# Per-batch norm, transposes and routing logits of the first feed-forward moved into the first attention's pipeline

## The diff under test

Each batch's layer norm statistics, norm, transposes and routing logits are done two batches later inside the steps of `attention0` (statistics in step 0, norm in 1, transposes at the end of 2, the split in 3, logits at the end of 3, their copy in 4), in the PSUM bank `bq`, which holds the projected queries otherwise. The 16th batch is done inside the first steps of `sparse_ffn`, where GpSimd also computes the normed rows for the scatter. The five pieces of the shared expert's weights are loaded when the last projection is through, and split in the drain steps 2 to 6. The gate's weights are split ahead of the attention. The call of `normalise` for this layer is gone; the second layer's stays. In `sparse_ffn` the routing's first operations run in later steps. The memory of the attention's weights is shared with the feed-forward's in one tensor, and `wo_stage` lies in `xT`. Two batches, not one, stand ahead of the hardware loop.

```diff
-            for g in range(G):
-                step(0, g, lambda lag, g=g: g >= lag, True)
-            with eng.Fori(1, B - 1) as b:
+            for b in range(2):
+                for g in range(G):
+                    step(b, g, lambda lag, n=b * G + g: n >= lag, True)
+            with eng.Fori(2, B - 1) as b:
                 for g in range(G):
                     step(b, g, lambda lag: True, True)
             for g in range(G):
...
 
+        def finished(b):
+
+            return not isinstance(b, int) or b >= 2
+
+        def next_weights(b, g):
+
+            if not isinstance(b, int) or b < B:
+                return ()
+            return range(len(feed["chunks"]))[g - 2:g - 1] if g >= 2 else ()
+
+        def staged(q):
+
+            ring = len(feed["stage"])
+            return feed["stage"][q % ring][:, 0:feed["chunks"][q][0].shape[-1]], fw_loaded[q % ring], 16 * (q // ring + 1)
+
         def late_groups(b, g):
 
...
+            sp.wait_ge(k_projected, B * G)
+            for q, (src, _, _) in enumerate(feed["chunks"]):
+                into, sem, _ = staged(q)
+                reach(sp, fw_low, q - len(feed["stage"]) + 1)
+                sp.dma_start(into, src).then_inc(sem, 16)
 
...
+
+            def f_turn(f, more):
+                pe.wait_ge(q_taken, n_of(f + 2, 3) if more else B * G)
+                pe.wait_ge(f_normed, f + 1)
+                for k in range(KT):
+                    done = nc.tensor.transpose(bq[:, k, :], fxn[:, k * P:(k + 1) * P], ident)
+                done.then_inc(f_turned, 1)
+
+            def f_project(f, more):
+                pe.wait_ge(q_taken, n_of(f + 2, 4) if more else B * G)
+                pe.wait_ge(f_low, f + 1)
+                terms = [(k, a, c) for k in range(KT) for a, c in ((0, 0), (0, 1), (1, 0))]
+                for j, (k, a, c) in enumerate(terms):
+                    done = nc.tensor.matmul(bq[:, 0, 0:NL], xT[a][:, k, f, :], feed["gate_w"][c][:, k, :],
+                                            start=(j == 0), stop=(j == len(terms) - 1))
+                done.then_inc(f_logits, 1)
 
...
                 reach(pe, q_taken, n)
+                if finished(b) and g == 3:
+                    pe.wait_ge(f_low, b - 1)
+                if finished(b) and g == 4:
+                    pe.wait_ge(f_taken, b - 1)
                 for j in range(2):
                     for a in range(KT * 2):
...
                     turn_qk(b, g - 2)
+                if finished(b) and g == 2:
+                    f_turn(b - 2, live(0))
+                if finished(b) and g == 3:
+                    f_project(b - 2, live(0))
 
...
+                dve.sem_inc(waited, 1)
+                nc.vector.bn_stats(fst[:], x[:, b, :]).then_inc(f_stats, 1)
+
+            def f_aggregate(f):
+                dve.wait_ge(f_stats, f + 1)
+                dve.sem_inc(waited, 1)
+                nc.vector.bn_aggr(feed["mv"][:], fst[:]).then_inc(f_moments, 1)
+
+            def f_norm(f):
+                dve.wait_ge(f_rs, f + 1)
+                nc.vector.scalar_tensor_tensor(out=fxn[:], in0=x[:, f, :], scalar=feed["mv"][:, 0:1],
+                                               in1=feed["rs"][:, f].unsqueeze(1).broadcast_to([P, D]), op0=ALU.subtract,
+                                               op1=ALU.mult).then_inc(f_normed, 1)
+
+            def f_take_low(f):
+                dve.wait_ge(f_high, f + 1)
+                nc.vector.tensor_tensor(xT[1][:, :, f, :], bq[:, 0:2, :], xT[0][:, :, f, :],
+                                        ALU.subtract).then_inc(f_low, 1)
+
+            def split_next(b, g):
+                for q in next_weights(b, g):
+                    w, sem, count = staged(q)
+                    dve.wait_ge(fw_high, q + 1)
+                    dve.wait_ge(sem, count)
+                    nc.vector.scalar_tensor_tensor(out=feed["chunks"][q][2], in0=w, scalar=WS, in1=feed["chunks"][q][1],
+                                                   op0=ALU.mult, op1=ALU.subtract).then_inc(fw_low, 1)
 
             def step(b, g, live, more):
...
+                if finished(b) and g == 3:
+                    f_take_low(b - 2)
...
+                if finished(b) and g == 1:
+                    f_norm(b - 2)
                 if more and g == 3:
                     x_first_norm(b + 1)
...
             x_first_norm(0)
...
 
+            def f_scale(f):
+                pool.wait_ge(f_moments, f + 1)
+                nc.gpsimd.tensor_tensor(fve[:], feed["mv"][:, 1:2], r["eps"][:, 0:1], ALU.add).then_inc(f_ve, 1)
+                nc.gpsimd.tensor_tensor(feed["mean"][:, f].unsqueeze(1), feed["mv"][:, 0:1], r["nth"][:, 0:1], ALU.mult)
+                pool.wait_ge(f_ve, f + 1)
+                nc.gpsimd.tensor_tensor(feed["rs"][:, f].unsqueeze(1), fve[:], r["half"][:, 0:1], ALU.pow).then_inc(f_rs, 1)
...
                     scales(b, g - 1)
+                if finished(b) and g == 0:
...
+
+            def f_take_high(f):
+                act.wait_ge(f_turned, f + 1)
+                nc.scalar.activation(xT[0][:, :, f, :], bq[:, 0:2, :], ACT.Copy).then_inc(f_high, 1)
+
+            def f_take_logits(f):
+                act.wait_ge(f_logits, f + 1)
+                nc.scalar.activation(feed["logit"][:, f, :], bq[:, 0, 0:NL], ACT.Copy, scale=1.0 / WS).then_inc(f_taken, 1)
+
+            def split_next(b, g):
+                for q in next_weights(b, g):
+                    w, sem, count = staged(q)
+                    act.wait_ge(sem, count)
+                    nc.scalar.activation(feed["chunks"][q][1], w, ACT.Copy, scale=WS).then_inc(fw_high, 1)
 
...
             def step(b, g, live, more):
+                if finished(b) and g == 3:
+                    f_take_high(b - 2)
+                if finished(b) and g == 4:
...
 
...
+            def turn_last():
+
+                pe.wait_ge(s["xn_r"], 1)
+                for k in range(KT):
+                    done = nc.tensor.transpose(bh[1][:, k * P:(k + 1) * P], xn[:, B - 1, k * P:(k + 1) * P], ident)
+                done.then_inc(s["last_turned"], 1)
+
+            def project_last():
+                pe.wait_ge(s["last_low"], 1)
+                terms = [(k, a, c) for k in range(KT) for a, c in ((0, 0), (0, 1), (1, 0))]
+                for j, (k, a, c) in enumerate(terms):
+                    done = nc.tensor.matmul(br[:, 1, 0:NL], xT[a][:, k, B - 1, :], gw[c][:, k, :],
+                                            start=(j == 0), stop=(j == len(terms) - 1))
+                done.then_inc(s["last_logits"], 1)
...
+                if n == 0:
+                    turn_last()
+                if n == 1:
+                    project_last()
                 if n >= 2:
                     down_tile(n - 2)
-                if n == 4:
+                if n == 5:
                     rank()
...
+                if n == 0:
+                    act.wait_ge(s["last_turned"], 1)
+                    nc.scalar.activation(xT[0][:, :, B - 1, :], bh[1].rearrange("p (k s) -> p k s", k=KT),
+                                         ACT.Copy).then_inc(s["last_high"], 1)
                 if n == 1:
+                    act.wait_ge(s["last_logits"], 1)
+                    nc.scalar.activation(logit[:, B - 1, :], br[:, 1, 0:NL], ACT.Copy,
+                                         scale=1.0 / WS).then_inc(s["logits_r"], 1)
+                if n == 2:
                     act.wait_ge(s["shifted_r"], 1)
                     nc.scalar.activation(ex[:, :, 0:E], shifted[:, :, 0:E], ACT.Exp)
...
+            def take_last_low():
+                dve.wait_ge(s["last_high"], 1)
+                nc.vector.tensor_tensor(xT[1][:, :, B - 1, :], bh[1].rearrange("p (k s) -> p k s", k=KT),
+                                        xT[0][:, :, B - 1, :], ALU.subtract).then_inc(s["last_low"], 1)
...
+                if c == 0:
+                    dve.wait_ge(s["xn_r"], B)
...
+                if n == 0:
+                    take_last_low()
+                if n == 2:
+                    shift()
+                if n == 3:
                     scores()
-                if n == 2:
                     find_best()
-                if n == 3:
+                if n == 4:
                     pick()
-                if n == 4:
                     shares()
                 if n == 5:
                     place()
...
+            last = slice(B - 1, B)
+            nc.gpsimd.tensor_tensor(mean[:, last], mv[:, 0:1], r["nth"][:, 0:1], ALU.mult)
+            nc.gpsimd.tensor_tensor(rs[:, last], mv[:, 1:2], r["eps"][:, 0:1], ALU.add).then_inc(s["last_ve"], 1)
+            pool.wait_ge(s["last_ve"], 1)
+            nc.gpsimd.tensor_tensor(rs[:, last], rs[:, last], r["half"][:, 0:1], ALU.pow).then_inc(s["last_rs"], 1)
+            pool.wait_ge(s["last_rs"], 1)
+            pool.sem_inc(s["waited"], 1)
+            for b in range(-1, B - 1):
+                b %= B
```

(115 more changed lines are left out.)

92 lines of the change are left out of this document (28 added, 64 removed).

## The program it belongs to

```
LN(x) = (x - mean) / sqrt(var + 1e-5)
x += tanh(g_xattn[0]) * attention_fp8(LN(x), ctx)    # 8 groups, self and cross attention, 16 batches of 128 rows x 256
h = LN(x)                                            # the first feed-forward, 2048 rows in all
probs = softmax(h @ gate_w.T)                        # 16 experts
w, idx = top_k(probs, 4); w = w / w.sum()
shared = (silu(h @ Sg.T) * (h @ Su.T)) @ Sd.T * sigmoid(h @ shared_gate_vec.T)
routed = sum over the 4 picks of w * expert(h)       # inner width 176
x += tanh(g_ffn[0]) * (shared + routed)
x += tanh(g_xattn[1]) * attention_alibi(LN(x), ctx)
x += tanh(g_ffn[1]) * moe(LN(x))                     # 8 experts, top 2
```

## Where the time went without the edit

| | us |
|---|---|
| median of 3 runs | 1711.41 (1707.94 to 1721.1) |
| the profiled execution: its time | 1711.55 |
| the profiled execution: its span | 1709.8 |
| PE busy | 1506.5 (88%) |
| DVE busy | 1269.7 (74%) |
| ACT busy | 1034.7 (61%) |
| POOL busy | 826.5 (48%) |

### One profiled run, no edit

One profiled execution on the slowest core, in us unless ns is written; L12 is line 12 of the kernel. 1 busy time (PEld: TensorE's weight loads), 2 busy tenths in 40 slices (PEclk: granted clock), 3 DMA queues, 4 the chain that ended last, 5 costly groups with the idle time before them and its releaser, 6 DMA issues. The chain is left out here.

```text
span 1709.8 us, 40170 instructions
## 1 busy us (share of the span) xinstructions
PE 1506.5 (88%) x11666; PEld 1165.9 (68%) x11666; DVE 1269.7 (74%) x4601; ACT 1034.7 (61%) x3244; POOL 826.5 (48%) x1254
## 2 busy tenths in 40 slices
PE   0589999999999999999578879995799997799998
PEld 0479888988888888899444457774466665355554
DVE  5589999999999999999677546664777774544544
ACT  4578888778888888878443435553466664222222
POOL 0666666666666676666306744443655562000000
PEclk9999999999999999999879889998899997699999
DMA  7494300000000000000114634443221100000000
GB/s 297 150 227 109 68 0 0 0 0 0 0 0 0 0 0 0 0 0 1 49 35 130 204 111 123 124 127 124 92 63 60 59 27 3 1 13 1 13 12 12
DMA packets 75227, 95.58 MB, mean 56 GB/s; under 512 B 32139, under 2 KB 60299, under 8 KB 73607
## 3 DMA queue, kind: packets, MB, share of 16 engines
q1 hardware_dynamic: 68278, 75.53, 15.2%
q0 software_dynamic: 6864, 19.01, 3.0%
HBM read 62.74 MB, written 40.43 MB: 60 GB/s over the span
## 5 line engine op out<-in xcount | busy, mean ns | idle before, releaser
L665 ACT ACTIVATE prob<-bS,ntop 128x128 f32<-128x128 f32 x512 | 186.2, 419 | 4.6 <-DVE ntop L474 4.4
L569 POOL TENSOR_TENSOR rs<-ve,half 128x6 f32<-128x6 f32 x128 | 176.8, 1381 | 0.0
L649 ACT COPY pT<-bP 128x512 f32<-128x512 f32 x128 | 75.6, 591 | 144.6 <-PE bP L331 144.6
L577 POOL TENSOR_SCALAR kv<-kv,rs,nb 128x128 f32<-128x128 f32 x256 | 149.6, 590 | 27.5 <-POOL nb L572 27.5
L451 DVE SCALAR_TENSOR_TENSOR qn<-qn,mv,rs 128x128 f32<-128x128 f32 x512 | 156.4, 366 | 6.6 <-POOL rs L569 5.1
L322 PE MATMUL bS<-kT,qT 128*128 128x128 f32 x1024 | 137.9, 278 | 10.8 <-ACT prob L665 10.8
L298 PE MATMUL bq<-w,xq 128*128 128x256 f16 x1024 | 135.3, 276 | 6.7 <-DVE xq L423 6.7
L636 ACT ACTIVATE qT<-bqT,vecs 128x256 f32<-128x256 f32 x256 | 134.6, 594 | 2.3 <-PE bqT L282 2.2
L322 PEld LDWEIGHTS bS<-kT,qT 128*128 128x128 f32 x1024 | 125.7, 193 | 14.0 <-issue 12.7
L339 PE MATMUL bO<-pT,kv 128*128 128x256 f32 x512 | 132.6, 382 | 1.6 <-ACT pT L649 1.6
L356 PE MATMUL bY<-wproj,catq 128*128 128x256 f16 x1024 | 132.7, 273 | 0.8 <-DVE catq L494 0.8
(11 more groups left out here) (296 smaller groups left out, 4315.4 us busy)
## 6 DMA issues: line engine op xcount, KB each, us to landing
f_xblk<-by_slot SPq DMA_DIRECT2D x79, 132.0 KB, 2.1
by_slot<-zeros SPq DMA_DIRECT2D x1, 10112.0 KB, 35.7
l_back<-by_pick SPq DMA_DIRECT2D x16, 512.0 KB, 3.5
f_wstage<-by_expert SPq DMA_DIRECT2D x16, 480.0 KB, 3.5
l_piece<-in_f_w SPq DMA_DIRECT2D x16, 312.0 KB, 2.8
wo_stage<-in_wproj SPq DMA_DIRECT2D x8, 512.0 KB, 4.4
by_expert<-in_f_w SPq DMA_DIRECT2D x18, 128.0 KB, 2.8
x<-in_x SPq DMA_DIRECT2D x1, 2048.0 KB, 8.5
```

Of the source, the lines that this page charges most:

```text
L569: nc.gpsimd.tensor_tensor(rs[:, t, :], ve[:], r["half"][:, 0:6], ALU.pow).then_inc(rs_ready, 1)
L577: done = nc.gpsimd.tensor_scalar(key, key, rs[:, t, 4 + j:5 + j], nb[:, t, j:j + 1], ALU.mult, ALU.add)
L665: done = nc.scalar.activation(prob[:, t, h, :], bS[:, h, :], ACT.Exp, bias=ntop[:, t, h:h + 1], accum_out=total[:, t, h:h + 1])
```

## Forecast, written ahead of the run

With TensorE 97.5% and VectorE 95% busy in the first attention, added work was taken to be hardly hidden, its order mattering more. Kernel before, stage, clock, batches, splitting, routing: 1711 - 27 - 3 + 30 + 4 + 3 = 1718 us, range 1697 to 1742.

## Measured

Change in run time: +1.1%.

| | before | after |
|---|---|---|
| median, us | 1712.09 (10 runs, 1707.94 to 1721.1) | 1730.52 (10 runs, 1726.94 to 1732.83) |
| ratio to before | | 1.0106, 95% interval 1.0089 to 1.0122 |
| span of the profiled execution, us | 1709.8 | 1727.4 |

A forecast was written before the change was run, and what follows sets the result against it.

The forecast's parts named there:

- likeliest case: Whole kernel: time within 1% of the kernel before, chance 0.50.
- the next (slower by over 1%, 0.33): Whole kernel: slower by over 1%, chance 0.33; faster by over 1% had 0.17.
- The stage that goes: Between attention and feed-forward: the stage from 848.12 to 875.45 us is removed, 27 us on the path.
- The stage's idle gaps: Feed-forward's start: the gaps dropped the clock (0.73 in its first 6 us); starting right behind attention saves about 3 us.
- The waits for the bank: Attention loop, TensorE: transposes wait for ScalarE's copy of bq, 0.5 us, and as much again before the logits, each batch.
- the work 0.6: Attention loop, TensorE: two added transposes and six small matmuls, some 0.6 us in each batch.
- VectorE's lag: Attention loop: VectorE waits for ScalarE's late copy of the high part ahead of its row maximum; 0.4 us each batch.
- the way to slower: Attention loop: VectorE can't catch up its 2.5 us wait, the lag reaches TensorE every batch; 48 us in all, 1736 us.
- the 3.2 feared: Attention loop: cost in us of each batch if VectorE's lag reaches TensorE in every batch, 48 us in all.
- Splitting the shared weights in the last steps: Attention's last steps: splitting five chunks, in a chain short of work rather than engines, costs 4 us.
- Routing that starts later: Feed-forward: routing starts two steps later and the scatter hangs on it, costing 3 us.

## Afterwards

### Why the prediction was right, and which of its steps were not

The prediction said 1718 us, no change that matters, from 1697 to 1742; measured were 1730.5 us, a ratio of 1.0106 to the kernel before. So the range held, and the outcome lies at the border between its likeliest case (within 1%, 0.50) and the next (slower by over 1%, 0.33). The main cause of the outcome is new waits in the first attention's fixed orders, not new work. Each batch of the loop became 2.07 us longer. With the transposes and the logits of the feed-forward put into another PSUM bank, at places where ScalarE had long read it, and VectorE's subtraction behind its statistics, all of the work still in the loop, a batch was only 0.44 us longer than before, and the kernel took 1705.4 us, 0.3% less than before and 23 us less than the changed one. The same change, ordered so, is a small gain.

- *The stage that goes saves 27 us.* Right but for 1.6 us. Measured 25.4: between the attention's last addition and the feed-forward's first matmul lay 33.0 us and lie 7.6.
- *The stage's idle gaps dropped the clock; it stays up without them and saves 3 us more.* This step failed, and nothing was saved. In the kernel before, the granted clock had fallen from 1.00 to 0.50 in the 6 us behind the attention's end, while semaphores were cleared and ahead of the stage that goes. That idle time stays, TensorE does nothing for 7.6 us, and the clock again fell to 0.50, the lower of the two levels (1.2 GHz). In the feed-forward's first 6 us it was 0.73 and is 0.53. The Trainium skill, "TensorE: Matmul & The Clock Gate", section "What's actually happening", says that "the default state is throttled, and activity releases the throttle"; the windows agree (0.50 in the idle time, 1.00 from 893 us on, with TensorE busy). And the routed blocks start when the scattered rows have come: TensorE waited 10.6 us for them (10.0 before), so a faster TensorE ahead of that need not have helped.
- *The waits for the bank cost twice 0.5 us, the work 0.6, VectorE's lag 0.4, together 2 us for each batch, 30 in all.* The total came out (2.07; the attention ends 36.8 us later, of which 7.7 are the splitting of weights, so 29.1), and so did the two waits as the trace shows them, 0.64 and 0.66 us. The division was wrong, so the total's closeness is in part luck. The work is worth 0.44. The stall ahead of the logits, with neither the other stall nor VectorE's wait, made the batch 1.66 us longer, so 1.2 more than the work. VectorE's wait for ScalarE, with neither stall, made it 2.33 longer, 1.9 more than the work. The costs don't add: 0.44, 1.2 and 1.9 are 3.5 already, and the changed kernel, which has one stall more, is at 2.07. With VectorE's wait in place the removal of a TensorE stall of 0.66 us gave back 0.14. By itself VectorE's lag was the largest term, not the smallest; but no run had both stalls without it, and it was a wait of 2.3 us in that kernel and is 1.81 in the changed one. What was named as the way to slower, a lag that reaches TensorE in every batch, is what the chip does (28 us in the kernel with that wait alone). In the changed kernel its price isn't paid on top of the stalls', so the batch stayed at 2.07 instead of the 3.2 feared.
- *Splitting the shared weights in the last steps costs 4 us.* Mis-sized: without it the attention ended 7.7 us earlier and the kernel took 8 us less. The engines have idle time there, but for three of the five pieces those of both ScalarE and VectorE, about 1.06 and 1.23 us each, stand in the chain from exponents to reciprocal.
- *Routing that starts later costs 3 us, since the scatter hangs on it.* Right in kind, mis-sized: from the feed-forward's first matmul to the row numbers it is 38.7 us instead of 32.5, 6.2 lost, and the span ended 17.6 us later, as the row numbers did (17.5). With the routing's operations back in their old steps, and the 16th batch's logits left out, the numbers came 5.5 us earlier and the kernel took 7 us less. VectorE was 47% busy from 893 to 905 us and 95% from 905 to 923; operations moved from the first stretch into the second. And ScalarE waited 1.44 us for VectorE's shifted logits, and VectorE then 3.10 us for ScalarE's next copy.

The misses are 3 us of clock, 3.7 of splitting, 3.2 of routing and 1.6 of the stage, less 0.9 of the attention: 10.6 of the 12.5 us between forecast and measurement. The rest is the kernel before, 1712.1 us over 10 runs instead of 1711, and a median that grew by 0.8 us more than the profiled span.

That the new work stalls at all comes from the banks: the attention holds eight PSUM tiles, and the new work writes one that ScalarE is still reading. The Trainium skill, "PSUM — Partial Sum Buffer", section "PSUM bank collisions raise a hardware error", asks for semaphores by bank, or by bank and group of 32 partitions, and not by address; these tiles use all 128 partitions, so a free half of a bank would be no way out. No run here tried that; the runs show that a bank whose reader is through costs no wait.

### What to carry to other kernels

Where every engine runs a fixed order and two are over 90% busy, price an added step by whom it waits for and where it stands, not by its duration: the same added work cost 0.44, 1.7, 2.1 or 2.3 us a batch by its place alone. Such waits don't add, so taking out one of two may give almost nothing (0.14 us here); look for the engine whose lag covers the other, and take out both before judging. In a drain, idle engines are not free: what is put ahead of the next link of the chain delays it, on each engine that it passes (7.7 us here for pieces of some 10 us), and work moved from an idle stretch of an engine to a full one is lost time if a later stage hangs on it. And before a saving of clock is put down to a stage that goes, look where the clock fell: here it fell ahead of that stage.

### What the runs showed of the hardware

The six logit matmuls of 17 columns took TensorE 0.16 us between other matmuls, and three times as much behind a stall. With the transposes and the logits both moved to the other bank, the next projection starts 0.16 us after the logits:

```profile
466.39 0.30 PE L320 MATMUL bqT<-gw,xT 128*128 128x17 f16 x6
466.55 0.71 PE L345 MATMUL bq<-arena,xq 128*128 128x256 f16 x5
```

With only the transposes moved, so that the logits stand behind their stall, the next scores start 0.47 us after them:

```profile
471.61 0.52 PE L320 MATMUL bq<-gw,xT 128*128 128x17 f16 x6 [0.66 <-ACT arena L766]
472.08 0.35 PE L371 MATMUL bS<-arena 128*128 128x128 f32 x1
```

So in these rows the stalled group took about 0.3 us more besides the wait itself. Another matmul follows it in each case, so that this is all the stall's doing isn't shown. And the clock in a stage that no change touched can differ between kernels: in the profiled execution with the transposes alone moved it rose to 0.95 and fell back to 0.5 for 5 us in the second attention, and that stage was 7.5 us longer; whether the clock made it so isn't shown. That kernel's times spread over 13 us, the changed kernel's over 6.
